# A depthwise convolution on TensorE: parts added by DVE before the turn into rows, bands in halves

### What does this kernel compute?

```python
def dwconv(x, w):           # 7x7, one kernel for each of 192 channels, 32x32 pixels, padding 3
    w = (w + rot90(w, 1) + rot90(w, 2) + rot90(w, 3)) * 0.25
    return conv(x, w, groups=192)
x = x + dwconv(layernorm_over_channels(x), w)
t = tokens(x)                                   # (B, 1024, 192)
h = quantize(layernorm(t) @ sign(W1 - mean).T + b1)
t = t + quantize(gelu(h) @ sign(W2 - mean).T + b2)
```

### What does the change do?

Each unit's two products, of the kernel's high and low part, are added by DVE (`join`, after ACT has copied one of them to CH), and the sum is turned, so that `to_rows` makes four turns in place of eight and `add_x` one addition in place of two. `to_rows` of the unit before now follows the whole convolution of a unit. The columns are turned two units ahead, into two PSUM banks. A band's row of 32 partitions comes in two halves that leave out the zeros beside them: eight loads a unit in place of four, with pieces of 1064 bytes in place of 896. In the band the next column of a weight tile stands 56 bytes on in place of 14. The strips in DRAM hold their zeros from two stores out of a zeroed slot; the kernel values are read by two loads, one of them in front of the loads of x.

```diff
-TW = 2 * W - 1
...
-STRIP = TW * KROW
-BANDW = W * KROW
+QIN = 4
+QOUT = UC // PC // QIN
+QROW = QIN * KS
+WIN = W // 2 + PAD
+SKIP = W // 2 - PAD
+TLEN = W // 2 + WIN + PAD - 1
+TAP = KOFF - SKIP
+ZT = TLEN - TAP - KS
+LOADS = 2 * CG
...
-        kz_d = nc.dram_tensor("kz_d", (C, STRIP), F16).ap()
+        kz_d = nc.dram_tensor("kz_d", (PC * NU, 2 * QOUT, TLEN * QROW), F16).ap()
...
-        BAND = [f.bitcast(F16).rearrange("p (q m a) -> p q m a", q=2 * UG, a=KS) for f in BANDF]
+        BAND = [f.bitcast(F16).rearrange("p (o m q a) -> p o q m a", o=QOUT, q=QIN, a=KS) for f in BANDF]
...
-        CO = sb("CO", [P, 2, 2, UG, BH])
+        CO = sb("CO", [P, 2, UG, BH])
+        CH = sb("CH", [P, 2, UG, BH])
...
-        kraw = sb("kraw", [C // 2, 2, KS, KS])
-        kacc = sb("kacc", [C // 2, 2, KS, KS])
-        KQ = sb("KQ", [C // 2, 2, TW, 2, KS], F16)
+        kraw = sb("kraw", [PC * NU, UC // PC, KS, KS])
+        kacc = sb("kacc", [PC * NU, UC // PC, KS, KS])
+        KQ = sb("KQ", [PC * NU, QOUT, 2, KS, QIN, KS], F16)
...
-        turned = bank[0][:, 0:UG * BH]
+        turned = [bank[i][:, 0:UG * BH] for i in (0, 6)]
...
-        back = [psum[0:BH, i * 512:(i + 2) * 512] for i in (5, 1)]
+        back = [bank[i][0:BH, :] for i in (5, 2, 1)]
...
-        def band_source(k, c):
-
-            return bass.AP(tensor=kz_d.tensor, offset=(k * UC + c) * STRIP,
-                           ap=[[KROW, W], [PC * STRIP, 2 * UG], [1, BANDW]])
+        def band_source(k, c, half):
+
+            return bass.AP(tensor=kz_d.tensor, offset=(2 * QOUT * (c * NU + k) * TLEN + half * PAD) * QROW,
+                           ap=[[QROW, W // 2], [TLEN * QROW, 2 * QOUT], [1, WIN * QROW]])
...
+        def kernel_load(c):
+            return (kraw[c * NU:(c + 1) * NU].rearrange("p q a b -> p q (a b)"),
+                    cw.rearrange("(k q s) o a b -> s k q (o a b)", s=PC, k=NU)[c])
+
+        def back_of(k, q):
+
+            return back[1 + q if k == NU - 1 else 0]
+
+        def pieces_of(k):
+
+            return [(2, pair, slice(0, 2)) for pair in range(2)] if k < NU - 1 else \
+                [(q + 1, pair, slice(q, q + 1)) for q in range(2) for pair in range(2)]
+
+        def parts(k, pair, half, banks):
+            return sums[k % 2][HALF[half], banks, pair::2, :]
+
+        def joined(tile, half, i, banks):
+            return tile[HALF[half], i].rearrange("p (q g) n -> p q g n", q=2)[:, banks]
...
+            sp.dma_start(*kernel_load(0)).then_inc(ld_k, 16)
             for b in range(B):
                 sp.dma_start(NATL[:, b * H:(b + 1) * H, :], x[b, 0:P].rearrange("c (h w) -> c h w", h=H)).then_inc(ld_x[0], 16)
...
-            sp.wait_ge(st_ker, 16)
+            sp.wait_ge(st_ker, 48)
...
                 for i in range(CG):
-                    c = i % PC
-                    dst = BANDF[k % SLOTS][i * W:(i + 1) * W].bitcast(F16).rearrange("p (q c n) -> p q c n", q=2 * UG, c=PC)
-                    sp.dma_start(dst[:, :, c, :], band_source(k, c)).then_inc(ld_band[k % SLOTS], 16)
+                    for half in range(2):
+                        c = i % PC
+                        first = (c * W + (0 if half else SKIP)) * QROW
+                        dst = BANDF[k % SLOTS][i * W + half * WH:i * W + (half + 1) * WH].bitcast(F16).rearrange("p (l n) -> p l n", l=2 * QOUT)
+                        sp.dma_start(dst[:, :, first:first + WIN * QROW], band_source(k, c, half)).then_inc(ld_band[k % SLOTS], 16)
...
-            pool.memset(KQ[:, :, :, :, :], 0.0).then_inc(kq_zero, 1)
...
-            act.dma_start(kraw[:, :, :, :], cw.rearrange("(p s) o a b -> p s (o a) b", s=2)).then_inc(ld_k, 16)
+            act.dma_start(*kernel_load(1)).then_inc(ld_k, 16)
+            act.wait_ge(blank[1], 1)
+            for t0 in (0, TAP + KS):
+                act.dma_start(kz_d[:, :, t0 * QROW:(t0 + ZT) * QROW], BANDF[1][0:PC * NU].bitcast(F16)[:, 0:2 * QOUT * ZT * QROW]
+                              .rearrange("p (l n) -> p l n", l=2 * QOUT)).then_inc(st_ker, 16)
...
-            act.dma_start(kz_d.rearrange("(p s) n -> p (s n)", s=2), KQ[:, :, :, :, :].rearrange("p s t l a -> p (s t l a)")) \
+            act.wait_ge(ker_step, 4 + 2 * QOUT)
+            act.dma_start(kz_d[:, :, TAP * QROW:(TAP + KS) * QROW], KQ[:, :, :, :, :, :].rearrange("p o l t q a -> p (o l) (t q a)")) \
                 .then_inc(st_ker, 16)
...
-                    act.activation(halves(k, pair, 0), turned4(pair), ACT.Copy).then_inc(xhi, 1)
+                    act.activation(halves(k, pair, 0), turned4(k, pair), ACT.Copy).then_inc(xhi, 1)
...
             def gather(k):
-
-                for q in range(2):
-                    act.wait_ge(conv, 2 * k + q + 1)
-                    if k >= 2 and q == 0:
-                        act.wait_ge(rows, k - 1)
-                    act.activation(CO[:, k % 2, q], sums[k % 2][:, q], ACT.Copy).then_inc(summed, 1)
+                for need, pair, banks in pieces_of(k):
+                    act.wait_ge(conv, 2 * k + need)
+                    if k:
+                        act.wait_ge(joint, 2 * k - 1 + pair)
+                    act.activation(joined(CH, 1, pair, banks), parts(k, pair, 0, banks), ACT.Copy).then_inc(summed, 1)
...
             high1(0)
+            high1(1)
             for k in range(NU):
-                if k + 1 < NU:
-                    high1(k + 1)
+                if k + 2 < NU:
+                    high1(k + 2)
...
-            dve.wait_ge(ld_k, 16)
+            dve.wait_ge(ld_k, 32)
...
             for k in (1, 2, 3):
-                for s in range(2):
-                    v.tensor_tensor(out=kacc[:, s, :, :], in0=(kraw if k == 1 else kacc)[:, s, :, :], in1=rot(s, k),
-                                    op=ALU.add).then_inc(ker_step, 1)
-                n += 2
-                dve.wait_ge(ker_step, n)
+                v.tensor_tensor(out=kacc[:, :, :, :], in0=(kraw if k == 1 else kacc)[:, :, :, :], in1=rot(k),
+                                op=ALU.add).then_inc(ker_step, 1)
+                dve.wait_ge(ker_step, k)
...
+            kt = [kacc[:, o * QIN:(o + 1) * QIN].rearrange("p q a j -> p j q a") for o in range(QOUT)]
+            for o in range(QOUT):
+                v.tensor_copy(KQ[:, o, 0, :, :, :], kt[o]).then_inc(ker_step, 1)
+            for o in range(QOUT):
+                dve.wait_ge(ker_step, 5 + o)
+                v.tensor_tensor(out=KQ[:, o, 1, :, :, :], in0=kt[o], in1=KQ[:, o, 0, :, :, :], op=ALU.subtract).then_inc(ker_step, 1)
...
             def low1(k):
                 for pair in range(2):
                     dve.wait_ge(xhi, 2 * k + pair + 1)
-                    v.tensor_tensor(out=halves(k, pair, 1), in0=turned4(pair), in1=halves(k, pair, 0), op=ALU.subtract) \
+                    v.tensor_tensor(out=halves(k, pair, 1), in0=turned4(k, pair), in1=halves(k, pair, 0), op=ALU.subtract) \
                         .then_inc(xlo, 1)
+
+            def join(k):
+                if k >= 2:
+                    dve.wait_ge(rows, k - 1)
+                for i, (_, pair, banks) in enumerate(pieces_of(k)):
+                    dve.wait_ge(summed, 2 * k + i + 1)
+                    v.tensor_tensor(out=joined(CO, pair, k % 2, banks), in0=parts(k, pair, 1, banks), in1=joined(CH, 1, pair, banks),
+                                    op=ALU.add).then_inc(joint, 1)
...
-                    y = back[k == NU - 1][:, i * n * 2 * W:(i + 1) * n * 2 * W].rearrange("p (c w l) -> p l w c", w=W, l=2)[:, :, rev, :]
-                    v.scalar_tensor_tensor(out=xk, in0=y[:, 1], scalar=1.0 / (XSC * KSC), in1=xk, op0=ALU.mult, op1=ALU.add) \
-                        .then_inc(x1_low, 1)
-                    dve.wait_ge(x1_low, k + i + 1)
-                    last = v.scalar_tensor_tensor(out=xk, in0=y[:, 0], scalar=1.0 / (XSC * KSC), in1=xk, op0=ALU.mult, op1=ALU.add)
+                    y = back_of(k, i)[:, i * n * W:(i + 1) * n * W].rearrange("p (c w) -> p w c", w=W)[:, rev, :]
+                    last = v.scalar_tensor_tensor(out=xk, in0=y, scalar=1.0 / (XSC * KSC), in1=xk, op0=ALU.mult, op1=ALU.add)
                 last.then_inc(x1, 1)
...
             dve.wait_ge(pads, 2)
             low1(0)
+            low1(1)
...
-                if k + 1 < NU:
-                    low1(k + 1)
+                if k + 2 < NU:
+                    low1(k + 2)
                 if k:
                     add_x(k - 1)
+                join(k)
                 if 8 <= k < NU - 1:
                     lower_statistics((k - 8) * 11, min(W, (k - 7) * 11))
             add_x(NU - 1)
...
-                else:
-                    pe.wait_ge(xlo, 2 * k)
+                elif k > 1:
+                    pe.wait_ge(xlo, 2 * (k - 1))
...
-                        last = t.matmul(o, BAND[k % SLOTS][:, 2 * g + pair, :, a], XT[:, k * UG + g, pair, :, a:a + H],
+                        last = t.matmul(o, BAND[k % SLOTS][:, (2 * g + pair) // QIN, (2 * g + pair) % QIN, :, a], XT[:, k * UG + g, pair, :, a:a + H],
...
```

(64 more changed lines are left out.)

### What does the profiler show before the change?

One profiled execution on the slowest core, in us unless ns is written; L12 is line 12 of the kernel. 1 busy time (PEld: TensorE's weight loads), 2 busy tenths in 40 slices (PEclk: granted clock), 3 DMA queues, 4 the chain that ended last, 5 costly groups with the idle time before them and its releaser, 6 DMA issues.

```text
span 191.5 us, 3973 instructions; the slowest of 8 cores (185.3 to 191.5 us)
## 1 busy us (share of the span) xinstructions
PE 151.5 (79%) x1588; PEld 117.9 (62%) x1588; DVE 141.3 (74%) x314; ACT 120.6 (63%) x203; POOL 56.4 (29%) x82
## 2 busy tenths in 40 slices
PE   0029959699999999979989999997989999992000
PEld 0027529599999999879956766753746566561000
DVE  6472967326575655788899989899599999716993
ACT  3003769255446779996675989988999988333100
POOL 8900297699400000000209693000000000000940
PEclk9999999789999999999999999999999999998555
DMA  4891999979999999900000000000000000000456
GB/s 125 217 192 38 184 162 160 215 162 225 181 214 207 223 218 212 199 12 3 0 2 0 3 0 0 0 5 0 0 0 3 0 0 3 2 0 0 138 163 193
DMA packets 16504, 17.53 MB, mean 92 GB/s; under 512 B 2377, under 2 KB 14793, under 8 KB 16486
## 3 DMA queue, kind: packets, MB, share of 16 engines
q1 hardware_dynamic: 15030, 16.90, 41.3%
q10 hardware_dynamic: 1456, 0.38, 1.2%
HBM read 14.58 MB, written 2.70 MB: 90 GB/s over the span
## 4 chain that ended last, share of the span: by engine, by line
PE 51%; DVE 17%; DMA 15%; ACT 9%; SPq 3%; issue 2%; DVEq 2%
PE psum L1040 11%; PE psum L1080 11%; PE psum L920 10%; DMA area<-kz_d 8%; DMA area<-x 7%; PE psum L1084 6%; PE psum L884 3%; DVE xn_words L870 3%; PE psum L880 2%; PE psum L937 2%; DVE XT L867 2%; ACT xn_words L401 2%; DVE am L760 2%; DVE SB L699 2%; PE psum L908 2%
## 5 line engine op out<-in xcount | busy, mean ns | idle before, releaser
L920 PE MATMUL psum<-XT,area 128*128 128x96 f16 x672 | 41.7, 220 | 2.0 <-DVE XT L640 1.3
L920 PEld LDWEIGHTS psum<-XT,area 128*128 128x128 f16 x672 | 40.1, 142 | 2.7 <-issue 1.5
L640 DVE TENSOR_TENSOR XT<-psum,XT 64x384 f16<-64x384 f32 x24 | 13.4, 559 | 21.6 <-ACT XT L415 21.2
L363 POOL TENSOR_TENSOR xn_words<-area,XT 64x512 f32<-64x512 f32 x3 | 7.3, 2476 | 60.2 <-ACT area L545 60.2
L485 ACT ACTIVATE area<-psum,b1s 128x768 f32<-128x768 f32 x24 | 21.6, 901 | 5.0 <-PE psum L1040 4.1
L760 DVE TENSOR_REDUCE am<-area 128x1 f32<-128x1536 f32 (+2 forms) x14 | 20.8, 1511 | 1.0 <-ACT area L485 0.9
L522 ACT ACTIVATE area<-area,gm 128x768 f32<-128x768 f32 x24 | 20.6, 933 | 0.4 <-DVE gm L807 0.4
L880 PE MATMUL psum<-identf,area 128*96 128x128 f32 x32 | 8.9, 427 | 13.1 <-DMA area<-x 13.1
L415 ACT ACTIVATE XT<-psum 64x384 f16<-64x384 f32 x24 | 12.0, 499 | 11.3 <-PE psum L908 11.0
L384 ACT ACTIVATE X<-psum 96x384 f32<-96x384 f32 x16 | 6.8, 498 | 16.7 <-PE psum L884 16.7
L355 POOL TENSOR_SCALAR xn_words<-X,VR,SM 96x192 f32<-96x192 f32 x24 | 14.1, 680 | 10.3 <-DVE xn_words L743 8.6
(11 more groups left out here) (155 smaller groups left out, 329.5 us busy)
## 6 DMA issues: line engine op xcount, KB each, us to landing
area<-kz_d SPq DMA_DIRECT2D x48, 224.0 KB, 5.1
area<-x SPq DMA_DIRECT2D x3, 512.0 KB, 7.4
out<-XT SPq DMA_DIRECT2D x2, 512.0 KB, 2.6
area<-x SPq DMA_DIRECT2D x3, 256.0 KB, 11.0
out<-xn_words SPq DMA_DIRECT2D x3, 256.0 KB, 2.9
area<-w SPq DMA_DIRECT2D x1, 540.0 KB
area<-w SPq DMA_DIRECT2D x1, 480.0 KB
out<-XT SPq DMA_DIRECT2D x1, 384.0 KB, 2.3
```

Of the source, the lines that this page charges most:

```text
L640: v.tensor_tensor(out=halves(k, pair, 1), in0=turned4(pair), in1=halves(k, pair, 0), op=ALU.subtract) \
L920: last = t.matmul(o, BAND[k % SLOTS][:, 2 * g + pair, :, a], XT[:, k * UG + g, pair, :, a:a + H], start=(a == 0), stop=(a == KS - 1))
```

### How long did it take before?

| | before |
|---|---|
| time, median of 3 runs | 195.14 us (193.76 to 195.45) |
| time of the profiled execution | 193.36 us |
| its span, slowest core | 191.5 us (cores 185.3 to 191.5) |
| first column turn of the convolution begins | 34.1 us |
| last addition into X ends | 94.4 us |
| issue of one load of x by the sync engine's queue | 0.42 us |
| a band load: each, in all | 224 KB, 48 |

### What was predicted before the run?

TensorE was taken to set the pace in most of the convolution. Terms: 195.1 - 4.0 - 0.6 + 0.7 + 0.6 = 191.8, put at 192.2 us for late joins or loads; range 189.8 to 195.0.

### Did it help?

Change in run time: +2.1%.

The kernel became slower. The changed kernel took 197.28 us (median of 4 runs, 195.76 to 197.75), the kernel before 194.59 us (4 runs, 193.76 to 195.45); the ratio of runs set against each other is 1.0214, with a 95% interval of 1.016 to 1.0268. The profiled execution of the changed kernel took 195.76 us, its span is 194.0 us (slowest core; the cores lie between 190.9 and 194.0).

A forecast was written before the change was run, and what follows sets the result against it.

The forecast's parts named there:

- Half of the turns go, 0.44 us in each of nine units: Convolution, units up to the eighth: halving TensorE's turns into rows saves about 0.44 us a unit, 4.0 us in all.
- The rival: Convolution's weight reads at 56 bytes load slower: 10 ns on 672 matmuls, 6.7 us, giving 198.7 us; slower overall 0.11.
- The tail: Behind the last convolution: joins add DVE work, one 0.41 us addition is saved twice; 0.7 us charged net.
- Waits for bands are 0.6 us in all: Convolution: TensorE's waits for kz_d total 0.6 us, and removing them gives up to 0.6 us.
- A join costs 0.56 us, DVE stays below TensorE: Convolution units: DVE loses one 0.69 us addition, gains two joins of 0.56 us, and stays under 3 us a unit.
- Nothing is gained beside ACT's weight copies: Later units, 71.5 to 84.3 us: ACT is busy 12.29 of 12.80 us copying weights, TensorE waits; no gain counted.
- The start costs 0.6 us, a guess: Before the loads of x: one more issue of 0.42 us, and two stores of zeros beside them; 0.6 us charged.

### Why the prediction missed

The forecast was 192.2 us, in a range of 189.8 to 195.0, with a chance of 0.62 for faster by over 1%; the kernel took 197.28 us and is 2.1% slower (1.6 to 2.7%; 1.4% by the medians of 194.59 and 197.28 us).

**The main cause is the weight read.** The band was laid out anew so that its loads have longer pieces, and with that the 128 columns of a weight tile, which TensorE loads ahead of each of the 672 matmuls of the convolution, stand 56 bytes apart in place of 14. A weight load of the same shape then took 161 ns in place of 142, and a matmul came 9.8 ns later, 0.55 us in a unit of 56. Half of the turns into rows saved 0.43 us a unit. Put in numbers by itself: the kernel before with only this spacing changed was 1.7% slower (1.0 to 2.5%), and the changed kernel with only this spacing put back was 0.4% faster than the kernel before (0.0 to 0.8%), so hardly to be told from it, in place of 2.1% slower. This one edit takes the whole loss away.

Point by point:

- *Half of the turns go, 0.44 us in each of nine units.* Right: the turns and the convolution's next row show 0.43 us. But the unit went from 4.20 to 4.32 us, and the stretch from the first convolution to the second turn of W1 stayed at 41.32 us.
- *The rival: if weights 56 bytes apart load more slowly, 10 ns each, the time is 198.7 us; no row speaks for it.* This is the step that failed. The rival was named and nearly rightly priced for one matmul (9.8 ns), and then dismissed because no row seemed to speak for it. That its total lies near the measured 197.28 us is in part luck, and the total is a little off (192.2 + 6.7 is 198.9). Over the stretch from the first convolution to the first hidden product the spacing cost 4.03 us when put into the kernel before (70.65 against 66.62), and gave back 2.57 us when taken out of the changed kernel, not 6.7: with the slow read the waits for bands go, and with the fast one they come. The tail, which cost 2.1 us more than charged, made up part of the difference. And a row did speak for the rival. In the groups by shape of the kernel before, 34 to 104 us, two weight loads have the same 128x128 f16:

```profile
L920 PEld LDWEIGHTS psum<-XT,area 128*128 128x128 f16 x672 | 40.1, 142 | 2.7 <-issue 1.5 <-DMA area<-kz_d 0.8
...
L957 PEld LDWEIGHTS psum<-W1A 128*128 128x128 f16 x28 | 2.7, 99 | 1.6
```

  The first reads the band, 14 bytes from column to column, and takes 142 ns; the second reads W1A, whose columns are neighbours, and takes 99 ns. Spacing had a price already. The changed kernel made to read neighbours took 97 ns, at 28 bytes 157 ns, at 56 bytes 161 ns.
- *The Trainium skill*, page "SBUF — State Buffer", section "Door 1: The DMA port swizzle", says of its 16-byte lines that "each access that crosses to a new line pays a penalty". The order of these four numbers agrees; their sizes less so. At 14 bytes seven steps of eight go to a new line, yet the price over neighbours is 45 ns against 64 ns at 56 bytes, 0.70 of it; and between 28 and 56 bytes, where every step crosses, 4 ns are still added. The measured numbers decide.
- *Waits for bands are 0.6 us in all.* This was read on one core: on the eight cores of the kernel before they are 0 to 2.9 us. The changed kernel had none, as forecast, but its weights were slow. With the old spacing read out of the new loads, TensorE waited 1.8 us for bands on the profiled core, and with neighbours 6.1 us. What in the loads sets that pace was not taken apart.
- *A join costs 0.56 us, DVE stays below TensorE.* Right: 560 ns, and in the units up to the ninth TensorE sets the pace, busy for 16.70 us of 16.70 at full clock.
- *Nothing is gained beside ACT's weight copies.* Right: 6.30 us between the turns of W1 and W2 became 6.65.
- *The tail costs 0.7 us.* The mechanism was right, the size was not: 2.8 us. From the end of the last convolution to the statistics it is 4.05 us in place of 2.31, since the turn and the addition of the unit before, and four joins of 1.53 us together, follow it in a row. Another 1.07 us goes behind that, which I had not seen: TensorE stood idle for the joins (0.35 us busy of 2.00 on the slowest core), its next turns of X and with them ACT's copies of X began later, and its granted clock fell to 0.55. On the one core whose clock stayed at 1.00 this stretch still took 8.79 us in place of 8.23, so about half of the 1.07 us is the later start and half came with the clock. With the old spacing and two of TensorE's turns put into that gap, the clock stayed at 1.00 on seven cores and the stretch was back at 8.23 us there; on the eighth, the slowest of that execution, the clock fell to 0.50, and the time showed no gain.
- *The start costs 0.6 us, a guess.* The first convolution began at 33.89 us in the median of the cores in place of 32.66, but on the core where it began last, at 35.87 in place of 37.44. No run took the start apart.

How the parts add up shows in the medians of the eight cores' traces: the stretch from the first convolution to the first hidden product is 69.29 us after and 66.62 before; with the old spacing read it is 66.72, and with the gap of the tail filled besides, 65.09. With the old spacing the convolution itself takes 3.1 us less than before the change (52.96 in place of 56.08), most of the gain that had been looked for, and the tail takes it back. No run gave the changed kernel its old tail alone, so what the tail is worth in the measured time stays open.

### What carries over to other kernels?

A layout chosen for the loads is also the layout that TensorE reads weights in: before changing it, look in the trace for two weight loads of the same shape with different spacing and compare their mean times. Pieces can be shortened without harm only down to a point: 1064 to 532 bytes cost next to nothing here, 266 bytes made the loads the limit. The work moved behind TensorE's last convolution was paid in full (1.74 us more), and again in what follows (1.07 us), where TensorE's next work began late and, on most cores, at the lower clock.

### What did the runs show of the hardware?

- A weight load of 128x128 f16 took 97 ns with columns 2 bytes apart, 142 at 14, 157 at 28 and 161 at 56; 28 matmuls with their loads took 1.40, 1.65, 1.85 and 1.92 us.
- A packet of 266 bytes cost nearly as much as one of 532: 61 ns of engine time for each packet more, where the step from 1064 to 532 bytes cost 5.6 ns. The Trainium skill, page "DMA: Bandwidth & Descriptors", section "Specifications", gives 512 bytes as the least transfer for full rate; these three sizes agree.
- The loads of x reach the cores at different times: in the one profiled execution of the kernel before, TensorE's first turn began between 8.85 and 15.40 us on the eight cores, and between 10.82 and 13.91 in that of the changed kernel. The slowest cores are in part those whose x came last: before, the two that began last (at 13.12 and 15.40 us) had the longest spans, 191.5 and 191.4 us, and in the changed kernel the one that began last had 194.0 us.
